# A gated cross-attention and mixture-of-experts layer: four stacks, projection three batches ahead, source rows loaded at once, results over their tile's rows, combination shared between engines

### Which function is being tuned?

```python
# x, ctx: (8, 128, 256); mask all ones here
def xattn(target, source, mask):            # 16 heads of 8, over 256 positions
    q = Wq @ target + bq; k = Wk @ source + bk; v = Wv @ source + bv
    dot = einsum('bhdt,bhds->bhts', q, k) / sqrt(8)
    dot = m * dot - (1 - m) * 1e6           # m = mask x mask
    return einsum('bhts,bhds->bhdt', softmax(dot) * m, v)

def ffn(h):                                  # 1024 tokens of 256
    scores = sigmoid(h @ gate_w.T)           # 64 experts in 8 groups
    # the 4 best groups by their two best scores + bias, then the 8 best experts in them
    topk_w = 2.5 * chosen scores / their sum
    y = sum over the 8 experts of topk_w * (silu(h @ Wg.T) * (h @ Wu.T)) @ Wd.T   # inner width 176
    return y + shared(h)                     # the same form, inner width 352

x = x + tanh(g_xattn) * xattn(layernorm(x), ctx, mask)
x = x + tanh(g_ffn) * ffn(layernorm(x))
```

### Which lines change?

- Four stacks instead of three, and batches are projected three ahead instead of two (three before the first period). The value stacks move into the expert weights' buffer to make room.
- All source rows and the mask are loaded once at the start, the source rows into `x1all`, the mask over all partitions into `ysh`; no load of a batch's own.
- Expert results are written to `tok_rows`, over the rows that the tile was loaded from; `ffn_rows` and its filling with zeros are gone.
- The down weights of an expert are loaded by a transfer of their own, 96 partitions instead of 128.
- In TensorE's loop the rows of tile i+2 are transposed before the down product of tile i instead of after it.
- Batches 0 to 5 are combined on GpSimd, each after the gathers of the next batch; VectorE combines 6 and 7 after the loop, the last one row by row as its gathers land.

```diff
-AHEAD = 3
+AHEAD = 4
+MINUS_PAIR = -(1 + 49024 / 2 ** 23)
+IL = 96
-WN = KF * 2 * I + 2 * T
+WG = KF * 2 * I
+WN = WG + 2 * T
-        Vz = shared_sb[:, n_stack:n_stack + n_vz].rearrange(...)
-        mall = x1all[0:2 * MASK_ROWS, :, :].rearrange("p b t -> p (b t)")
+        Vz = W[:, :, :].rearrange("p n w -> p (n w)")[:, 0:n_vz].rearrange(...)
+        mall = ysh[0:2 * MASK_ROWS, :, :].rearrange("p b t -> p (b t)")
...
+            sp.dma_start(ysh[...], mask ... .broadcast_to([P, B * T])).then_inc(S["mask_in"], 16)
             sp.dma_start(xall[:, :, :], x.rearrange("b c t -> c b t")).then_inc(S["x_in"], 16)
+            sp.dma_start(x1all[:, :, :], ctx_in.rearrange("b c t -> c b t")).then_inc(S["src_in"], 16)
...
-            stack(0)
-            next_source(1)
-            stack(1)
-            next_source(2)
+            for b in range(AHEAD - 1):
+                stack(b)
             stack_max(0)
             sp.dma_start(shw[:, :], wshared).then_inc(S["shw_in"], 16)
             for b in range(B):
-                if b + 2 < B:
-                    stack(b + 2)
-                if b + 3 < B:
-                    next_source(b + 3)
+                if b + AHEAD - 1 < B:
+                    stack(b + AHEAD - 1)
                 if b + 1 < B:
                     stack_max(b + 1)
...
+            def load_expert(e, n):
+                sp.dma_start(W[:, n, 0:WG], wexp[bass.ds(e, 1), :, :] ...).then_inc(w_in[n], 16)
+                sp.dma_start(W[0:IL, n, WG:WN], wdown[bass.ds(e, 1), :, :] ...).then_inc(w_in[n], 16)
-                    sp.dma_start(W[:, n, :], wexp[bass.ds(e, 1), :, :] ...).then_inc(w_in[n], 16)
+                    load_expert(e, n)
                     load_rows(i, n)
-                    sp.dma_start(ffn_rows[bass.ds((i - NBUF) * P, P), :], YR[:, n, :]).then_inc(y_out[n], 16)
+                    sp.dma_start(tok_rows[bass.ds((i - NBUF) * P, P), :], YR[:, n, :]).then_inc(y_out[n], 16)
...
-                mul(srcm[:, :], src[:, :], mrow[:, :], ALU.mult)
+                mul(srcm[:, :], x1all[:, b, :], ysh[:, b, :], ALU.mult)
-                fill_results(b)
...
+            def combine(b):
+                if b == 0:
+                    pool.wait_ge(S["ysh_ready"], B)
+                pool.wait_ge(yg_in[b], 16 * TOP)
+                rows = YG[:, b, :, :]
+                chain = Order(pool, S["added"])
+                chain.n = ADDS * b
+                chain.step(nc.gpsimd.tensor_tensor(rows, rows, wall[:, b, :].unsqueeze(2).broadcast_to([P, TOP, T]), ALU.mult))
+                for n in (4, 2, 1):
+                    chain.step(nc.gpsimd.tensor_tensor(rows[:, 0:n, :], rows[:, 0:n, :], rows[:, n:2 * n, :], ALU.add))
+                chain.step(nc.gpsimd.tensor_tensor(accp[:, :], rows[:, 0, :], ysh[:, b, :], ALU.add))
+                chain.step(nc.gpsimd.tensor_scalar(accp[:, :], accp[:, :], tg[:, 1:2], None, ALU.mult))
+                if b >= 2:
+                    pool.wait_ge(res_out[b % 2], 16 * (b // 2))
+                chain.step(nc.gpsimd.tensor_tensor(res[:, b % 2, :], accp[:, :], x1all[:, b, :], ALU.add))
+                pool.dma_start(out[b, :, :], res[:, b % 2, :]).then_inc(res_out[b % 2], 16)
...
+                if 1 <= b < B - 1:
+                    combine(b - 1)
...
-            v.memset(Kst[64:MAX_ROWS, :, :, :], -1.0).then_inc(S["ones_ready"], 1)
+            v.memset(shared_sb[64:MAX_ROWS, n_stack // 2:n_stack], MINUS_PAIR).then_inc(S["ones_ready"], 1)
...
-            for b in range(B):
-                dve.wait_ge(yg_in[b], 16 * TOP)
+            for n in range(2):
+                b = B - 2 + n
+                if n == 0:
+                    dve.wait_ge(yg_in[b], 16 * TOP)
                 for k in range(TOP):
+                    if n:
+                        dve.wait_ge(yg_last[k], 16)
...
             # TensorE, tiles(r)
                     inner_t(i, n)
-                    gate_up(i + 1, n + 1, 16 * (r + 1 + (n + 1) // NBUF))
+                    gate_up(i + 1, n + 1, 32 * (r + 1 + (n + 1) // NBUF))
+                    rows_t(i + 2, n + 2, 16 * (r + 1 + (n + 2) // NBUF))
                     down(i, n, r is 0 and n < 2)
-                    rows_t(i + 2, n + 2, 16 * (r + 1 + (n + 2) // NBUF))
```

More of the change, by code:

```diff
@@ L29 @@
 IH = I // 2
+IL = 96
+ADDS = 7
 KF = T // P
@@ L70, in restart, with build @@
         self.n = 0
-def build(nc, x, ctx_in, mask, gx, gf, cst, wsm, bv, eb, wexp, wshared, out):
+def build(nc, x, ctx_in, mask, gx, gf, cst, wsm, bv, eb, wexp, wdown, wshared, out):
     f32, bf16, u32, i32 = mybir.dt.float32, mybir.dt.bfloat16, mybir.dt.uint32, mybir.dt.int32
@@ L104, in build @@
         powc = sb("powc", [P, B])
-        zeros = sb("zeros", [P, FILL * T])
+        zeros = sb("zeros", [P, NBUF * T])
         ident = cs[:, C_ID:C_ID + P]
@@ L125, in build @@
         n_stack, n_vz = AHEAD * HEADS * T, AHEAD * 2 * HEADS * CT
+        W = sb("W", [P, NBUF, WN])
         stacks = shared_sb[0:MAX_ROWS, 0:n_stack].bitcast(bf16).rearrange("p (n par h t) -> p n par h t", n=2, par=AHEAD, h=HEADS)
-        Vz = shared_sb[:, n_stack:n_stack + n_vz].rearrange("p (par s h c) -> p par s h c", par=AHEAD, s=2, h=HEADS)
-        mall = x1all[0:2 * MASK_ROWS, :, :].rearrange("p b t -> p (b t)")
+        Vz = W[:, :, :].rearrange("p n w -> p (n w)")[:, 0:n_vz].rearrange("p (par s h c) -> p par s h c", par=AHEAD, s=2, h=HEADS)
+        ysh = sb("ysh", [P, B, T])
+        mall = ysh[0:2 * MASK_ROWS, :, :].rearrange("p b t -> p (b t)")
         sint = shared_sb[:, 0:UNITS * GROUP * P].rearrange("p (u c) -> p u c", u=UNITS)
@@ L198, in build @@
         used = sb("used", [1, 1], i32)
-        W = sb("W", [P, NBUF, WN])
         XR = sb("XR", [P, NBUF, T])
@@ L206, in build @@
         YR = sb("YR", [P, NBUF, T])
-        acc = sb("acc", [P, T])
+        acc = sb("acc", [P, 2, T])
+        accp = sb("accp", [P, T])
         res = sb("res", [P, 2, T])
@@ L234, in values_of @@
             return bass.AP(flat.tensor, flat.offset + first, [flat.ap[0], [2 * CT, HH], [CT + VC, 2], [1, HD]])
-        names = """const_in x_in src_in mask_in mall_in pool_ready dve_order ve1_ready rs1_ready tanh_ready bias_ready xn_ready p0_ready r1_ready p1_ready
+        names = """const_in x_in src_in mask_in pool_ready dve_order ve1_ready rs1_ready tanh_ready bias_ready xn_ready p0_ready r1_ready p1_ready
             mrows_ready mrows_out qk_proj v_proj split_ready parts_out stacked v_ready s_ready s_used mparts_ready ones_ready
@@ L239, in build @@
             mv2_ready rs2_ready h_ready ht_ready ht_copied lg_ready lg_exp mb_ready rank_ready counted slot_sums slot_ready idx_ready match_ready weights_ready tables_kept pool_order idx_copied
-            scattered h_stored filled etab_col etab_row etab_ready
+            scattered filled etab_col etab_row etab_ready
             xt_ready xt_copied gu_ready sil_ready int_ready it_ready it_copied y_ready y_copied
-            results_filled stored_ready pool_paused res_ready
-            shw_in sh_ready sh_silu sh_int sh_y ysh_ready """.split()
+            stored_ready pool_paused res_ready
+            added last_out shw_in sh_ready sh_silu sh_int sh_y ysh_ready """.split()
         S = {n: sem(n) for n in names}
@@ L248, in build @@
         yg_in = [sem(f"yg_in{n}") for n in range(B)]
+        yg_last = [sem(f"yg_last{k}") for k in range(TOP)]
         res_out = [sem(f"res_out{n}") for n in range(2)]
@@ L260, in _ @@
                 sp.dma_start(dst, s).then_inc(S["const_in"], 16)
+            sp.dma_start(ysh[:, :, :].rearrange("p b t -> p (b t)"),
+                         mask.rearrange("b t -> (b t)").unsqueeze(0).broadcast_to([P, B * T])).then_inc(S["mask_in"], 16)
             sp.dma_start(xall[:, :, :], x.rearrange("b c t -> c b t")).then_inc(S["x_in"], 16)
-            def load_source(b):
-                sp.dma_start(src[:, :], ctx_in[bass.ds(b, 1), :, :].rearrange("a c t -> (a c) t")).then_inc(S["src_in"], 16)
-                sp.dma_start(mrow[:, :], mask[bass.ds(b, 1), :].broadcast_to([P, T])).then_inc(S["mask_in"], 16)
+            sp.dma_start(x1all[:, :, :], ctx_in.rearrange("b c t -> c b t")).then_inc(S["src_in"], 16)
             def stack(b):
@@ L332, in _ @@
             tiles_used = sp.value_load(used[0:1, 0:1], min_val=LEAST_TILES, max_val=TILES)
+            def load_expert(e, n):
+                sp.dma_start(W[:, n, 0:WG], wexp[bass.ds(e, 1), :, :].rearrange("a p n -> (a p) n")).then_inc(w_in[n], 16)
+                sp.dma_start(W[0:IL, n, WG:WN], wdown[bass.ds(e, 1), :, :].rearrange("a p n -> (a p) n")).then_inc(w_in[n], 16)
             def load_weights(i, n):
                 e = sp.value_load(etab[0:1, bass.ds(i, 1)], min_val=0, max_val=E - 1)
-                sp.dma_start(W[:, n, :], wexp[bass.ds(e, 1), :, :].rearrange("a p n -> (a p) n")).then_inc(w_in[n], 16)
+                load_expert(e, n)
             def load_rows(i, n):
@@ L382, in fill_rows @@
```

(83 more changed lines are left out.)

13 lines of the change are left out of this document (removed).

### What did one profiled run look like?

One profiled execution on the slowest core, in us unless ns is written; L12 is line 12 of the kernel. 1 busy time (PEld: TensorE's weight loads), 2 busy tenths in 40 slices (PEclk: granted clock), 3 DMA queues, 4 the chain that ended last, 5 costly groups with the idle time before them and its releaser, 6 DMA issues.

```text
span 826.6 us, 9714 instructions
## 1 busy us (share of the span) xinstructions
PE 534.1 (65%) x2442; PEld 309.5 (37%) x2442; DVE 333.5 (40%) x898; ACT 170.8 (21%) x396; POOL 280.8 (34%) x502
## 2 busy tenths in 40 slices
PE   0306291777646476574766798999888888898600
PEld 0102050333323143331322355666556555566400
DVE  7303240363616335153744332333333333333288
ACT  0000041141404123031432221222222222222100
POOL 0201150205447083583677770000043125132240
PEclk9999996565756556555665798999999999999955
DMA  2051797344424544347144154999999999999920
GB/s 91 2 89 29 121 379 188 112 86 174 93 58 185 93 173 98 80 170 212 55 186 172 51 174 160 288 298 287 291 304 314 305 322 333 298 307 319 322 71 32
DMA packets 70236, 151.29 MB, mean 183 GB/s; under 512 B 9777, under 2 KB 44594, under 8 KB 68922
## 3 DMA queue, kind: packets, MB, share of 16 engines
q1 hardware_dynamic: 53554, 99.06, 42.0%
q0 software_dynamic: 15504, 50.87, 16.5%
q10 hardware_dynamic: 1152, 1.05, 0.4%
HBM read 92.52 MB, written 58.23 MB: 182 GB/s over the span
## 4 chain that ended last, share of the span: by engine, by line
PE 24%; DMA 14%; POOL 7%; DVE 6%; issue 4%; ACT 3%; SPq 2%; DVEq 0%; POOLq 0%
PE ps L1105 12%; DMA XR<-tok_rows 8%; PE pt L1120 7%; DVE acc L901 4%; ACT XT L596 3%; POOL tok_rows L456 3%; PE pj L1098 2%; DMA YG<-mrows_d 2%; DMA src<-ctx_dram 1%; DMA tok_rows<-h,idx 1%; DVE mx L696 1%; DMA YG<-mt 1%; DMA parts_d<-parts 1%; SPq L290 1%; PE pj L1062 1%
## 5 line engine op out<-in xcount | busy, mean ns | idle before, releaser
L696 DVE TENSOR_REDUCE mx<-ps 128x2 f32<-128x512 f32 x128 | 85.3, 686 | 164.3 <-PE ps L940 162.6
L1105 PE MATMUL ps<-W,XT 128*128 128x352 f32 x356 | 130.6, 490 | 20.4 <-ACT XT L596 20.1
L940 PE MATMUL ps<-YG 76*128 76x256 bf16 x256 | 72.1, 388 | 109.6 <-DMA YG<-mrows_d 77.5
L560 ACT ACTIVATE PT<-pt 128x512 f32<-128x512 f32 x128 | 74.9, 598 | 117.8 <-PE pt L961 117.6
L865 DVE TENSOR_TENSOR INT<-SIL,ps 128x176 f32<-128x176 f32 x89 | 30.0, 337 | 153.8 <-ACT SIL L601 153.8
L1120 PE MATMUL pt<-W,INTT 88*128 88x256 f32 x352 | 91.2, 381 | 0.0
L1105 PEld LDWEIGHTS ps<-W,XT 128*128 128x128 f32 x356 | 61.0, 191 | 60.7 <-ACT XT L596 39.0
L940 PEld LDWEIGHTS ps<-YG 76*128 76x128 bf16 x256 | 27.2, 125 | 139.6 <-DMA YG<-mrows_d 79.8
L503 POOL TENSOR_TENSOR poolpad<-powc 128x1 f32<-128x1 f32 x32 | 6.1, 193 | 214.9 <-DMA ffn_rows<-YR 214.8
L1120 PEld LDWEIGHTS pt<-W,INTT 88*128 88x128 f32 x352 | 67.3, 191 | 23.9 <-issue 0.5
L961 PE MATMUL pt<-YG 79*128 79x256 bf16 x256 | 70.5, 382 | 6.8 <-DMA YG<-mt 5.7
(11 more groups left out here) (171 smaller groups left out, 645.3 us busy)
## 6 DMA issues: line engine op xcount, KB each, us to landing
W<-wexp_dram SPq DMA_DIRECT2D x92, 608.0 KB, 5.0
tok_rows<-zeros POOLq DMA_DIRECT2D x33, 512.0 KB, 7.3
ffn_rows<-zeros POOLq DMA_DIRECT2D x32, 512.0 KB, 6.3
XR<-tok_rows SPq DMA_DIRECT2D x92, 128.0 KB, 4.8
ffn_rows<-YR SPq DMA_DIRECT2D x88, 128.0 KB, 4.6
YG<-parts_d SPq DMA_DIRECT2D x72, 64.0 KB
YG<-parts_d SPq DMA_DIRECT2D x24, 192.0 KB
parts_d<-parts SPq DMA_DIRECT2D x8, 384.0 KB, 2.8
```

The costliest lines, as they stand in the source:

```text
L560: nc.scalar.activation(PT[:, hp % QUAD, s, :, :], pt[:, n % 2, :].rearrange("p (h t) -> p h t", h=2), ACT.Exp).then_inc(S["probs_ready"], 1)
L696: v.tensor_reduce(mx[:, tt, 2 * u:2 * u + 2], ps[:, n % 2, :].rearrange("p (h s) -> p h s", h=2), AX.X, ALU.max).then_inc(S["s_used"], 1)
L940: last = mm(ps[:, n % 2, a * T:(a + 1) * T], Qst[0:ROWS, b % AHEAD, 2 * u + a, tt * P:(tt + 1) * P], Kst[0:ROWS, b % AHEAD, 2 * u + a, :], ...
L1105: last = mm(ps[:, n % 2, 0:2 * I], XT[:, n % 2, k, :], W[:, n % NBUF, k * 2 * I:(k + 1) * 2 * I], start=(k == 0), stop=(k == KF - 1))
```

### What were the times without the change?

| | us |
|---|---|
| median of 3 runs | 834.21 (831.21 to 834.55) |
| profiled execution | 828.91, span 826.6 |

### Faster or slower?

The edit saved 8.8% of the run time.

| | before | after |
|---|---|---|
| median, us | 833.39 (831.21 to 834.55) | 760.94 (756.91 to 761.75) |
| ratio | | 0.9122, 95% interval 0.9089 to 0.9155 |
| profiled span, us | 826.6 | 754.6 |

The two traces, cut at the first and the last gate matmul of the expert loop (`ps<-W,XT`), say where the 72 us lie. "First" and "eighth batch" are the starts of ScalarE's copies `avs<-pav`, which close a batch's attention.

What follows compares the result with a forecast made beforehand. Attention was taken as bound by a chain around TensorE, not one full engine; the expert part had DMA engines 0.95 busy. 834 - 30 (attention) - 24 (tail) - 8 (expert part) = 772 us, range 742 to 802.

Steps and rivals of the forecast that it cites:

- attention: Attention part, to about 480 us: of TensorE's 45.9 us of waits for stacked rows, 30 us gained; bank waits stay.
- the expert loop: Expert part, 3.25 us a tile: waits for transposed rows, 20.1 us, go and a tile moves 66 KB less; 8 us gained.
- The tail: After the last tile: six of eight combinations move from VectorE to GpSimd, end near 802 instead of 826.6; 24 us less.
- the source loads: Attention: all source rows on chip, with fourth stack and earlier projection, take loads off the path; within the 30 us.
- a price for the zeros: Attention: the 16.8 MB of zeros written for the results are gone; no time of their own given.
- The start: Before the first attention: the third projection, with its stack ahead of the first maxima rows, costs near 10 us once.
- The opposite way: Late rows pace loop at 3.45 us, adding 18; start eats 25, GpSimd adds 15, attention gains nothing: about 840; slower 0.03.
- the bytes: Expert loop, DMA engines 0.95 busy: a tile moves 66 KB less of about 980; part of the 8 us gained.
- The feared slowing of the loop by GpSimd: Within the opposite case: GpSimd slows VectorE's products on the path by 15 us.

Runs made afterwards that it cites:

- the depth alone: Kernel before with four stacks instead of three and the projection three batches ahead, sources batch by batch and zeros as before: 851.44 us, ratio 1.0277.

### Why was the prediction right in its sum and wrong in two of its terms?

**The time.** 772 us were forecast and 760.9 measured, inside 742 to 802. That the sum held is in good part luck, because two errors of opposite sign lay in it: attention was forecast at 30 us less and gave 71, the expert loop was forecast at 8 us less and took 21 more. The tail, forecast at 24 us less, gave 21.5.

**The main cause of the gain** is that TensorE no longer waits for a batch's stacked rows during the attention of the batch before: 66.1 us of such waits in the seven periods after the first batch before the change, none after it. Three parts of the change make up the gain of 71.4 us at the first matmul of the experts: source rows that are all on chip, a fourth stack with a projection one batch earlier, and no zeros written for the results. That matmul came at 497.9 us before the change and at 426.5 after it. With the early source loads alone it came at 473.1 (the kernel took 810.5 us). With everything but the fourth stack it came at 453.4 (784.7 us), and the fourth stack brought the last 26.9 us. With the zeros put back into the changed kernel it came at 441.0, 14.5 us late (774.6 us). The parts don't add: the fourth stack alone, in the kernel before, made the whole 23 us slower (851.4 us).

**The step that was mis-sized: attention.** The prediction took 30 us from TensorE's 45.9 us of waits for the stacked rows and asked for nothing more. The 45.9 us were read from 160 us on; from the first batch's end, at 126.6 us, they are 66.1, with the longest of all, 20.2 us, in the part left out. All of them went: with the fourth stack alone missing from the changed kernel 49.7 us were left, and with it none. Left out were the source loads: it counted them as helping the same waits, but they were a chain of their own. Each was issued behind the previous stack, and GpSimd waited 20 to 30 us for it ahead of seven of the eight projections; loading them all at the start was worth 24.8 us by itself. Left out too was a price for the zeros, which it named as gone and gave no time; they cost 14.5 us. With them, TensorE waited 33.0 us instead of 21.3 for the three rows of maxima.

**A term that nobody priced: the fill.** The -1 in some rows of the stacks is now written as pairs in f32 elements instead of one by one in bf16: 12,288 bf16 elements a partition took 10.30 us, the same bytes as 6,144 f32 elements 5.18 us. With three stacks the first projection's input came at 23.75 instead of 30.17 us. It also closes the account. From early sources alone (473.1 us) to everything but the fourth stack (453.4) the first matmul of the experts comes 19.7 us earlier. Of these, 5.4 are there at the first batch's end, where the zeros make no difference (134.6 us with them and 134.7 without); the other 14.3 are near the 14.5 measured for the zeros. No run changed the fill alone.

**The start.** A third projection before the first attention was to cost near 10 us. The fourth stack cost 20.4 there: the first batch's attention ends at 114.3 us with three stacks and at 134.7 with four, and 3.7 us of that are longer fills. It is paid from a larger gain, as the other seven batches fall from 289.4 to 241.8 us. In the kernel before the same step cost 40.8 us, 5.9 of them longer fills, as each projection there waits for its own sources and comes 35 us after the last.

**The step that failed: the expert loop.** The prediction weighed 20.1 us of waits for the transposed rows against rows wanted 0.9 us earlier, and expected a gain. The opposite way that it named, rows landing too late for a circle of two tiles, 3.45 us a tile and 18 us more, is what happened: 3.43 us a tile and 20.9 us more. A slot is free when the down product ends, its rows come to TensorE 7.4 us later (603.1 to 610.53), and the new order bars the down product two tiles on until they do. Waits for rows grew from 10.0 to 61.0 us. With the old order put back the loop fell from 302.2 to 288.7 us and the kernel to 744.2. So the order made 13.5 of the 20.9 us, and the cut transfer of the next paragraph about 9. In the old order the circle spans three tiles instead of two. The arithmetic that shows this could be done from the trace of before: 0.8 us from a down product's end to the issue of the rows, 4.8 us to their landing (median), 0.3 us from their transposes to the next down product and 1.0 us for it make 6.9 us for two tiles at the least, already 3.4 a tile against the 3.2 that the loop took. It was done, for the opposite case, and then not believed. (The 840 us given for that case come out as 834 - 24 + 18 + 15 = 843 only if the 25 us of the longer start are what eats the gain in attention; added on top they would make 868.)

**The second step that failed: the bytes.** 66 KB less a tile were to help a part whose DMA engines are 0.95 busy. They did not, since the same change cut the weights into two transfers with rows of 2,816 and 2,048 bytes instead of one with 4,864: at a busy share of 0.93 to 0.96 the engines then moved 277 to 290 GB/s instead of 315. With one transfer again, and the old order, the loop took 279.7 us instead of 288.7 and the kernel 737.3 us, the lowest of all that ran. The Trainium skill, DMA: Bandwidth & Descriptors, section "Why small descriptors are slow (HBM only)", names an overhead of about 3 cycles a packet beside one cycle for each 32 bytes, which as an estimate from that page is an overhead of 2.0% at 4,864 bytes and of 3.4 and 4.7% at 2,816 and 2,048, so about 2% lost by the cut. The direction agrees with the trace; the loss here, 8 to 12% of the rate, is larger, and the measurement decides.

**The tail.** This step was right. VectorE's eight combinations took 4.76 us each behind the last tile; six are now done by GpSimd in its waits, and VectorE closes the last batch 749.75 + 0.48 = 750.2 us into the span, 3 us after the last gather's issue. A batch on GpSimd takes 26.0 / 6 + 21.7 / 6 and three operations of 0.7 to 0.9 us, 10.3 us together, where near 11 were forecast. The product of 2,048 elements a partition, one of whose inputs is a single weight for each 256 elements, took 3.62 us. The sums, with two full inputs, took 1.27 us for 512 elements and 2.35 for 1,024, which in a straight line is an estimate of 4.5 us for 2,048. The Trainium skill, GPSIMD Engine Reference, section "3.1 Elementwise — side-by-side cycle accounting", measures 4.50 us for an add of that size. The sums of this trace agree with it; the product was quicker. The feared slowing of the loop by GpSimd isn't there: with the old order and one transfer the loop is 279.7 us with GpSimd combining, 281.3 before the change without.

**What stays open.** Why the rate falls by 8 to 12% was not taken apart into row length, number of transfers, and 96 instead of 128 partitions in the second. The wait for the maxima's rows, 21.3 us, is the largest new one in attention: four times their transfers are issued within 2 us behind those of a stack, and take 10.9 to 11.6 us to land; once they follow 4 us behind, and take 6.75 us. No run tried the other order of these two. Nor did one load a tile's rows apart from its weights, though their buffer is free once they are transposed, about two tiles before the down product that now releases it.

### What carries over to other kernels?

When a step is moved forward in a ring of buffers, write down the circle it closes: from the buffer's release over issue, landing and use to the next release, divided by the number of tiles it spans; the wait that the move removes is worth nothing if the circle is longer than the present pace. Give a deeper pipeline to a stage only once every input of that stage is free of the stage behind; otherwise its fill is bought at the slow pace, as the 23 us lost by the depth alone show. And in a stretch where the DMA engines are 0.95 busy, fewer bytes in more transfers with shorter rows can cost more than they save, as they did here. Count waits from where the stage begins: a window that starts too late leaves out a whole period.

### What was not expected of the hardware?

The DMA engines were as busy with 277 GB/s as with 315; the busy share did not tell the fast loop from the one slowed by two transfers with shorter rows. The counts of the two pages show the shorter rows: with two transfers, then with one, both in the old order.

```profile
DMA packets 74220, 128.42 MB, mean 173 GB/s; under 512 B 10505, under 2 KB 43530, under 8 KB 72786
```

```profile
DMA packets 63916, 134.45 MB, mean 184 GB/s; under 512 B 9033, under 2 KB 42058, under 8 KB 62482
```

The zeros were written by GpSimd's own queue at a mean DMA share of only 0.43 over the seven batches, and still small transfers of another queue came later: the waits for the maxima's rows rose from 21.3 to 33.0 us.

A fill's time went by the number of elements and not of bytes: 10.30 us for 12,288 bf16 elements a partition, 5.18 us for the same bytes as 6,144 f32 elements.
